# Turning softmax probabilities by VectorE's 32x32 transposes and a DRAM scratch in place of TensorE, in a fused attention and gated FFN kernel

## The chip, the cores and the metric

The kernel runs on one core of a Trainium2 chip. The metric is device time in microseconds, one execution; three runs are shown, and their median counts. Less is better. The profile is of one further execution, whose own time is given beside its span.

## What is computed

The input x is 8 sequences of 512 tokens with 512 features, fp32. The outer lines below are shortened from the reference; the inner ones are its own.

```python
s = attention(layernorm(x), W_Q, W_K, W_V, W_O, b_Q, b_K, b_V, b_O)   # causal, 16 heads of 128
g = silu(fp8_ffn(layernorm(x), L0_ffn_weight, L0_ffn_bias))           # one 512x512 layer, fp8-rounded
x = x + s * g
...
q = jnp.einsum('bpd,hde->bphe', x, W_Q) + b_Q
scores = jnp.einsum('bqhe,bkhe->bhqk', q, k) / ATTN_SCALE
scores = jnp.where(causal, scores, IGNORE)
attn = jax.nn.softmax(scores, axis=-1)
z = jnp.einsum('bkhe,bhqk->bqhe', v, attn)
out = jnp.einsum('bqhe,hed->bqd', z, W_O) + b_O
```

## The kernel before, in words

**Precision.** Every large product is made of three fp32r matmuls: each operand is split into a hi part (a rounding copy, by ScalarE) and a lo part (the rest, by VectorE or, for weights, GpSimd), and `product` (L310) adds hi*hi, hi*lo and lo*hi. So each result that is used as an operand passes through ScalarE and then VectorE on its way out of PSUM.

**Work.** The batch is taken in four groups of two sequences. Within a group the 16 heads are taken in eight pairs, so there are 32 pairs. A pair has four **units**, k = 0 to 3: sequence b = k // 2, head h = k % 2 of the pair; there are 128 units, and a unit is one head on one sequence. Its 512 queries are four tiles of 128, and of the keys only the causal part is computed, ten 128x128 blocks.

**What a unit does.** TensorE makes the scores (`scores`, L342) from q and k, which the unit before projected. VectorE adds the mask and takes the row extreme (L963), ScalarE takes exp with row sums (L577), VectorE takes the reciprocal (L967) and scales the rows (L971). TensorE turns the ten blocks (`turn_probs`, L351, transposes at L357) into the PSUM tensor that held the scores; ScalarE copies them out as pT_hi and pT_last (L600, L601), VectorE makes pT_lo (L991), and TensorE multiplies with v (`weigh_v`, L361) into z_ps. ScalarE and VectorE split z (L626, L1020), and `project_out` (L374) adds two heads at a time into two of the eight output tiles o.

**What sets the order.** Each engine's list is written by hand, in a `pair` function of its own (PE L427, ACT L569, DVE L950), and runs strictly in that order; semaphores tie the lists together. On TensorE the list of a unit is: scores(u), q of unit u+1, two o tiles of earlier z, k of unit u+1, the ten transposes, one half of v for a later unit (`project_v`), z of this unit. q and half of v share one PSUM bank (q_ps): q of the next unit waits for v_lo (L441), and v waits for q_lo (L482). In most pairs one unit also holds an FFN tile: VectorE rounds tokens to fp8 in six steps (`quantise`, L911), TensorE runs four bf16 matmuls (`ffn`, L383) into k_ps, and VectorE and ScalarE make the gate (L901, L549, L908).

**Queues.** SyncE issues the loads: raw weights for later heads, each waiting only for the tile that it overwrites to be free (`load_pair`, L248), and x for later groups (`load_x`). GpSimd makes the lo parts of the weights and finishes output tiles with its own queue (`finish`, L664).

## Time and profile before

| what | us |
|---|---|
| median of three runs (lowest, highest) | 2157.5 (2156.91, 2158.0) |
| the profiled execution, its own time | 2158.36 |
| its span in the trace | 2156.8 |
| TensorE busy | 2107.0 |
| VectorE busy | 1498.6 |
| ScalarE busy | 1045.5 |
| GpSimd busy | 433.2 |

The granted TensorE clock of the profiled execution is 0.992 of full speed. Matmuls overlap in the pipeline, so the spacing of two starts, and not a single duration, says what one costs. An operation's idle time is put down to what released it; a chain is followed back from the last instruction. DMA moved 100.84 MB, a mean of 47 GB/s.

### The profile page before, as it was taken

To read this page: it belongs to the slowest core of one execution; us is meant where nothing else is said; L and a number is where in the kernel's file an instruction comes from. 1 tells how busy PE (TensorE), PEld (TensorE's weight loads), DVE (VectorE), ACT (ScalarE), POOL (GpSimd) and SP (SyncE) were. 2 spreads that over 40 slices of the span, in tenths; PEclk is the share of its full clock that TensorE was granted. 3 is DMA by queue.
4 is the path that set the end of the run, shared out by engine and by line. 5 is a ranking of instruction groups with operands and counts; after the bars stand their busy time and mean duration, and the time that the engine had idled before them with its cause. 6 is when DMAs were issued, how large, how long until landed. Compare 5 with 4: busy or idle time off the path is not lost.

```text
span 2156.8 us, 36136 instructions
## 1 busy us (share of the span) xinstructions
PE 2107.0 (98%) x12101; PEld 1846.2 (86%) x12101; DVE 1498.6 (69%) x3145; ACT 1045.5 (48%) x2464; POOL 433.2 (20%) x281
## 2 busy tenths in 40 slices
PE   7999999999999999999999999999999999999998
PEld 7888878888888888888888888888888888888886
DVE  6877876766776666766676666667676667666676
ACT  3555534444545444544544544544445445445443
POOL 2111101110531110111152111111125211111013
PEclk9999999999999999999999999999999999999999
DMA  4022021010320100110131101001112111100101
GB/s 157 36 83 88 19 70 40 29 37 22 122 65 29 39 19 29 39 39 29 44 103 57 39 30 38 24 25 39 39 49 77 32 38 39 39 29 29 47 2 59
DMA packets 123527, 100.84 MB, mean 47 GB/s; under 512 B 4384, under 2 KB 102736, under 8 KB 123472
## 3 DMA queue, kind: packets, MB, share of 16 engines
q1 hardware_dynamic: 118992, 85.50, 12.7%
q0 software_dynamic: 4480, 14.68, 2.0%
q8 instruction: 25, 0.41, 0.1%
q14 instruction: 30, 0.25, 0.0%
HBM read 91.77 MB, written 8.39 MB: 46 GB/s over the span
## 4 chain that ended last, share of the span: by engine, by line
PE 87%; DVE 7%; issue 3%; ACT 2%; DVEq 0%; DMA 0%; ACTq 0%
PE q_ps L312 10%; PE q_ps L314 10%; PE q_ps L313 10%; PE scores_ps L357 6%; PE o_ps L312 5%; PE o_ps L314 5%; PE o_ps L313 5%; PE k_ps L312 5%; PE k_ps L313 5%; PE k_ps L314 5%; PE z_ps L312 3%; PE scores_ps L313 3%; PE scores_ps L312 3%; PE scores_ps L314 3%; PE z_ps L314 3%; PE z_ps L313 3%
## 5 line engine op out<-in xcount | busy, mean ns | idle before, releaser
L577 ACT ACTIVATE probs<-probs,least 128x128 f32<-128x128 f32 (+3 forms) x512 | 281.9, 552 | 189.3 <-DVE least L963 189.3
L312 PE MATMUL q_ps<-wv_hi,xT_hi 128*128 128x256 f32 x1024 | 301.8, 295 | 2.0 <-DVE q_lo L790 1.6
L971 DVE TENSOR_SCALAR probs<-probs,rowinv 128x128 f32<-128x128 f32 (+3 forms) x512 | 294.6, 640 | 4.6
L314 PE MATMUL q_ps<-wv_hi,xT_lo 128*128 128x256 f32 x1024 | 291.1, 284 | 0.0
L313 PE MATMUL q_ps<-wv_lo,xT_hi 128*128 128x256 f32 x1024 | 291.0, 284 | 0.0
L645 POOL TENSOR_TENSOR wo_lo<-raw_o,wo_hi 128x1024 fp32r<-128x1024 f32 x32 | 76.6, 2395 | 947.9 <-ACT wo_hi L513 947.9
L524 ACT ACTIVATE k_first<-k_ps,bias 128x128 f32<-128x128 f32 x128 | 47.0, 367 | 428.8 <-PE k_ps L314 428.8
L645 POOL TENSOR_TENSOR wqk_lo<-raw_qk,wqk_hi 128x1024 fp32r<-128x1024 f32 x64 | 153.9, 2404 | 485.1 <-ACT wqk_hi L505 485.1
L963 DVE CUSTOM_DVE_ANT_0 probs<-scores_ps,mask 128x128 f32<-128x128 f32 (+3 forms) x512 | 219.7, 485 | 5.7 <-issue 5.3
L312 PE MATMUL o_ps<-wo_hi,z_hi 128*128 128x512 f32 x512 | 203.8, 398 | 3.1 <-DVE z_lo L1020 1.7
L312 PE MATMUL k_ps<-xT_hi,wqk_hi 128*128 128x512 f32 x512 | 201.2, 393 | 5.2 <-DVE ffn_wT L896 5.2
L314 PE MATMUL o_ps<-wo_hi,z_lo 128*128 128x512 f32 x512 | 202.8, 396 | 0.0
L313 PE MATMUL o_ps<-wo_lo,z_hi 128*128 128x512 f32 x512 | 202.4, 395 | 0.0
L314 PE MATMUL q_ps<-xT_hi,wqk_lo 128*128 128x512 f32 x512 | 200.9, 392 | 0.0
L313 PE MATMUL k_ps<-xT_lo,wqk_hi 128*128 128x512 f32 x512 | 200.7, 392 | 0.0
L313 PE MATMUL q_ps<-xT_lo,wqk_hi 128*128 128x512 f32 x512 | 200.7, 392 | 0.0
L314 PE MATMUL k_ps<-xT_hi,wqk_lo 128*128 128x512 f32 x512 | 200.5, 392 | 0.0
L312 PE MATMUL q_ps<-xT_hi,wqk_hi 128*128 128x512 f32 x512 | 199.8, 390 | 0.6 <-DVE v_lo L796 0.6
L312 PEld LDWEIGHTS q_ps<-wv_hi,xT_hi 128*128 128x128 f32 x1024 | 197.8, 193 | 2.4 <-issue 1.8
L790 DVE SCALAR_TENSOR_TENSOR k_lo<-k_ps,bias,k_hi 128x512 fp32r<-128x512 f32 x128 | 95.9, 749 | 147.4 <-ACT k_hi L525 147.4
L313 PEld LDWEIGHTS q_ps<-wv_lo,xT_hi 128*128 128x128 f32 x1024 | 198.0, 193 | 0.0
L314 PEld LDWEIGHTS q_ps<-wv_hi,xT_lo 128*128 128x128 f32 x1024 | 197.4, 193 | 0.0
(124 smaller groups left out, 4797.3 us busy)
## 6 DMA issues: line engine op xcount, KB each, us to landing
raw_qk<-in_L_attn_W_Q_dram SPq DMA_DIRECT2D x64, 256.0 KB, 2.8
raw_qk<-in_L_attn_W_K_dram SPq DMA_DIRECT2D x64, 256.0 KB, 3.1
raw_v<-in_L_attn_W_V_dram SPq DMA_DIRECT2D x32, 512.0 KB, 3.6
raw_o<-in_L_attn_W_O_dram SPq DMA_DIRECT2D x32, 512.0 KB, 3.3
xn<-in_L_attn_x_dram SPq DMA_DIRECT2D x8, 1024.0 KB, 7.2
xres<-in_L_attn_x_dram POOLq DMA_DIRECT2D x28, 256.0 KB, 3.1
out_dram<-xres POOLq DMA_DIRECT2D x28, 256.0 KB, 2.3
gate<-in_L_attn_x_dram SPq DMA_DIRECT2D x6, 1024.0 KB, 5.5
```

The source lines that it names most:

```text
L312: nc.tensor.matmul(ps, left_hi, right_hi, start=first, stop=False, skip_group_check=True)
L313: nc.tensor.matmul(ps, left_hi, right_lo, start=False, stop=False, skip_group_check=True)
L314: return nc.tensor.matmul(ps, left_lo, right_hi, start=False, stop=last, skip_group_check=True)
L357: last = nc.tensor.transpose(scores_ps[:, at:at + P], probs[:, P_AT[i] + j * P:P_AT[i] + (j + 1) * P], ident[:])
L524: nc.scalar.activation(qk_first[i][:], qk_ps[i][:, 0:P], ACT.Identity, bias=column)
L577: e = nc.scalar.activation(probs[:, cols], probs[:, cols], ACT.Exp, bias=least[:, i:i + 1], scale=-1.0, accum_out=rowsum[:, i:i + 1])
L645: nc.gpsimd.tensor_tensor(lo, raw, hi.bitcast(F32), ALU.subtract).then_inc(done, 1)
L790: nc.vector.scalar_tensor_tensor(qk_lo[i][:], qk_ps[i][:], bias[:, ds(hd + i * HEADS, 1)], qk_hi[i][:].bitcast(F32), ALU.add, ALU.subtract ...
L963: nc.vector.tensor_tensor_reduce(probs[:, cols], scores_ps[:, S_AT[i]:S_AT[i] + (i + 1) * P], mask[:, (TT - 1 - i) * P:], -SCALE, BIG, ALU ...
L971: ins = nc.vector.tensor_scalar(probs[:, cols], probs[:, cols], rowinv[:, i:i + 1], None, ALU.mult)
```

## The change

Unit u's scaled probabilities no longer go to TensorE. ScalarE scales the rows (Copy with rowinv as scale), VectorE's transpose turns each 32x32 block within its group of 32 partitions into the SBUF tile `turned`, and SyncE moves the blocks between partition groups: one store of 640 KB to the scratch `turned_rows` in DRAM and, when that has landed, four loads of 160 KB, each for 32 partitions, back into `turned` (runs of 1,280 bytes). ScalarE and VectorE split `turned` in the next unit, after exp (`split_turned`, `rest_turned`), and TensorE takes z of unit u in unit u+1, between k and v. So `turned` is used again in each unit, and there is one of it. `pT_hi`, `pT_lo` and `pT_last` are now laid out by four blocks of 32 queries; `weigh_v` reads them with strides and writes z_ps in runs of 32 columns. Only the last unit is still turned by TensorE.

Around this, the lists are reordered: where h = 0 the two o tiles stand at the end of a unit on TensorE and their additions at the end of VectorE's list; the FFN matmuls stand behind scores; the quantise steps stand behind z_lo on VectorE; scores waits for `max_done` of the unit before. The raw W_O shares the buffer of the raw Q and K weights of head 1, and SyncE issues every weight load behind a unit's store and loads. The diff, cut to its core:

```diff
-PT_AT = [0, 4 * P, 7 * P, 9 * P]
-PT_PIECES = [(0, 4 * P), (4 * P, 9 * P)]
-PT_LAST = slice(PT_AT[3], P_COLS)
+B = 32
+QB = P // B
+PT_AT = [0, 4, 7, 9]
+PT_BLOCKS = 10
+PT_SPLIT = 9
+PT_PIECES = [(0, 4), (4, PT_SPLIT)]
+TURNS = [(0, 0, 1), (1, 0, 2), (2, 0, 2), (2, 2, 1), (3, 0, 2), (3, 2, 2)]
...
+    turned_rows = nc.dram_tensor("turned_rows", [P, QB * PT_BLOCKS * B], F32).ap()
...
-        raw_o = sb("raw_o", [2, D])
...
+        raw_o = raw_qk[1][:].rearrange("p a k e -> p a (k e)")
...
+        turned = sb("turned", [QB, PT_BLOCKS, B])
+        pT_hi, pT_lo = sb("pT_hi", [QB, PT_SPLIT * B], F32R), sb("pT_lo", [QB, PT_SPLIT * B], F32R)
+        pT_last, v_last = sb("pT_last", [QB, B]), sb("v_last", [GB, 2 * E])
...
+            def turn(n, k):
+                u = held(sp, n * 4 + k)
+                wait_apart(sp, turned_done, u + 1)
+                sp.dma_start(turned_rows, turned[:].rearrange("p a x c -> p (a x c)")).then_inc(turned_stored, 16)
+                wait_apart(sp, turned_stored, u * 16 + 16)
+                for b in range(QB):
+                    rows = turned_rows.rearrange("(a k) (b c) -> k a b c", a=QB, b=QB)[:, :, b, :]
+                    sp.dma_start(turned[b * B:(b + 1) * B].rearrange("p a x c -> p a (x c)"), rows).then_inc(turned_loaded, 16)
+            def pair(n, early=False, next_group=None, last=False):
+                coming = [held(sp, head(n + 1, h)) for h in range(2)]
+                for k in range(4):
+                    if not (last and k == 3):
+                        turn(n, k)
+                    if early and n == 1 and k == 0:
+                        sp.wait_ge(x_turned, GT)
+                        sp.wait_ge(first_peaks, 2)
+                        sp.dma_start(xn[:, 0:FFN_KT, :], ffn_rows).then_inc(ffn_loaded, 16)
+                    if early and n == FFN_PAIR and k == 2:
+                        sp.wait_ge(ffn_quant, 1)
+                        for b in range(GB):
+                            load_x(b, GT + b * TT)
+                    if k == 2 and not last:
+                        wait_apart(sp, wo_lo_done, n + 1)
+                        load_qk(1, coming[1])
+                        if not (isinstance(n, int) and n == PAIRS - 2):
+                            wait_apart(sp, wv_lo_done, n + 2)
+                            load_v(held(sp, head(n + 2, 0)))
+                    if k == 3 and not last:
+                        if not (isinstance(n, int) and n == PAIRS - 2):
+                            wait_apart(sp, wqk_lo_done, n * 2 + 3)
+                            load_qk(0, held(sp, head(n + 2, 0)))
+                        wait_apart(sp, wqk_lo_done, n * 2 + 4)
+                        load_o(coming[0])
...
-            def turn_probs(u):
-                pe.wait_ge(probs_done, u + 1)
...
+            def turn_last_probs(u):
+                pe.wait_ge(scaled, u * TT + TT)
...
-                    cols = slice(PT_AT[j], PT_AT[j + 1])
-                    product(z_ps[:, j * P:SEQ], v_hi[:, b, j, h * E:(h + 1) * E], v_lo[:, b, j, h * E:(h + 1) * E],
-                            pT_hi[:, cols], pT_lo[:, cols], j == 0, False)
-                last = nc.tensor.matmul(z_ps[:, SEQ - P:SEQ], v_last[:, b, h * E:(h + 1) * E], pT_last[:],
+                    right_hi, right_lo = (p[:, :, PT_AT[j] * B:PT_AT[j + 1] * B].rearrange("p a (i c) -> p a i c", c=B)
+                                          for p in (pT_hi, pT_lo))
+                    product(z_blocks[:, :, j:, :], v_hi[:, b, j, h * E:(h + 1) * E], v_lo[:, b, j, h * E:(h + 1) * E],
+                            right_hi, right_lo, j == 0, False)
+                last = nc.tensor.matmul(z_blocks[:, :, TT - 1, :], v_last[:, b, h * E:(h + 1) * E], pT_last[:],
...
-                    turn_probs(u)
...
+                    if not (first and k == 0):
+                        owner, pb, ph = (n, (k - 1) // 2, (k - 1) % 2) if k > 0 else (n - 1, 1, 1)
+                        weigh_v(u - 1, pb, ph, owner * 4 + 2 * pb + 2)
...
-                    weigh_v(u, b, h, n * 4 + 2 * b + 2)
...
+                    if h == 0 and not (first and k == 0):
+                        out_tiles()
...
+            turn_last_probs(4 * n - 1)
+            weigh_v(4 * n - 1, 1, 1, (n - 1) * 4 + 4)
...
+            def split_turned(u):
+                act.wait_ge(turned_loaded, u * (16 * QB) + 16 * QB)
+                nc.scalar.activation(pT_last[:], turned[:, :, PT_SPLIT, :], ACT.Copy)
+                for c0, c1 in PT_PIECES:
+                    nc.scalar.activation(pT_hi[:, :, c0 * B:c1 * B], turned[:, :, c0:c1, :].rearrange("p a x c -> p a (x c)"),
+                                         ACT.Copy).then_inc(pT_hi_done, 1)
...
+                    if not begin:
+                        split_turned(u - 1)
...
+                    if more:
+                        next_head = head(n + 1, 0) if k == 3 else head(n, (k + 1) % 2)
+                        split_qk(0, u + 1, next_head)
+                    act.wait_ge(inv_done, u + 1)
+                    for i in range(TT):
+                        cols = slice(P_AT[i], P_AT[i] + (i + 1) * P)
+                        nc.scalar.activation(probs[:, cols], probs[:, cols], ACT.Copy,
+                                             scale=rowinv[:, i:i + 1]).then_inc(scaled, 1)
...
+            def rest_turned(u):
+                for piece, (c0, c1) in enumerate(PT_PIECES):
+                    dve.wait_ge(pT_hi_done, u * 2 + piece + 1)
+                    nc.vector.tensor_tensor(pT_lo[:, :, c0 * B:c1 * B], turned[:, :, c0:c1, :].rearrange("p a x c -> p a (x c)"),
+                                            pT_hi[:, :, c0 * B:c1 * B].bitcast(F32), ALU.subtract).then_inc(pT_lo_done, 1)
...
+            def turn(u):
+                if not (isinstance(u, int) and u == 0):
+                    dve.wait_ge(pT_lo_done, u * 2)
+                for i, j, count in TURNS:
+                    if j == 0:
+                        dve.wait_ge(scaled, u * TT + i + 1)
+                    keys = probs[:, P_AT[i] + j * P:P_AT[i] + (j + count) * P].rearrange("p (j b c) -> p j b c", b=QB, c=B)
+                    at = [PT_AT[j + m] + i - j - m for m in range(count)]
+                    step = at[1] - at[0] if count == 2 else 1
+                    block = turned[:, :, at[0]:at[0] + (count - 1) * step + 1:step, :].rearrange("p b j c -> p j b c")
+                    ins = nc.vector.transpose(block, keys)
+                ins.then_inc(turned_done, 1)
...
-                    dve.wait_ge(inv_done, u + 1)
-                    for i in range(TT):
-                        cols = slice(P_AT[i], P_AT[i] + (i + 1) * P)
-                        ins = nc.vector.tensor_scalar(probs[:, cols], probs[:, cols], rowinv[:, i:i + 1], None, ALU.mult)
-                    ins.then_inc(probs_done, 1)
+                    if not begin:
+                        rest_turned(u - 1)
                     more = not (last and k == 3)
                     if more:
                         next_head = head(n + 1, 0) if k == 3 else head(n, (k + 1) % 2)
                         rest_qk(0, u + 1, next_head)
-                    if not (first and k < 2):
+                    if early:
+                        beside(n, k, 0)
+                    if more:
+                        turn(u)
...
-                    if not (last and k >= 2):
-                        rest_v(1 if k < 2 else 0, h, n * 4 + 3 + k)
+                    if not begin:
+                        owner, pb, ph = (n, (k - 1) // 2, (k - 1) % 2) if k > 0 else (n - 1, 1, 1)
+                        rest_z(u - 1, head(owner, ph), pb, ph)
                     if front:
                         for t in range(2, TT):
                             rest_x(b, t, next_group * GT + b * TT + t + 1)
+                    if quantised is not None:
+                        quantise(quantised, range(0, 4))
+                    if not (last and k >= 2):
+                        rest_v(1 if k < 2 else 0, h, n * 4 + 3 + k)
+                    if quantised is not None:
+                        quantise(quantised, range(4, 6))
```

Three places show the order. In the rows, an operation is named with its output and inputs, its shape and the semaphores that it waits for.

TensorE, first unit of the last pair (k = 0), from the end of k's projection on; before:

```order
L313 MATMUL k_ps<-xT_lo,wqk_hi 128x512
L314 MATMUL k_ps<-xT_hi,wqk_lo 128x512
L357 MATMUL scores_ps<-ident,probs 128x128 [waits probs_done]
L357 MATMUL scores_ps<-ident,probs 128x128 x9
L312 MATMUL q_ps<-wv_hi,xT_hi 128x256 [waits qk_lo_done,xT_lo_done]
L313 MATMUL q_ps<-wv_lo,xT_hi 128x256
```

and with the change:

```order
L342 MATMUL k_ps<-xT_hi,wqk_lo 128x512
L340 MATMUL z_ps<-pT_hi,v_hi 128x4x4x32 [waits z_lo_done,v_lo_done,pT_lo_done]
L341 MATMUL z_ps<-pT_lo,v_hi 128x4x4x32
L342 MATMUL z_ps<-pT_hi,v_lo 128x4x4x32
L340 MATMUL z_ps<-pT_hi,v_hi 128x4x3x32
L341 MATMUL z_ps<-pT_lo,v_hi 128x4x3x32
L342 MATMUL z_ps<-pT_hi,v_lo 128x4x3x32
L340 MATMUL z_ps<-pT_hi,v_hi 128x4x2x32
L341 MATMUL z_ps<-pT_lo,v_hi 128x4x2x32
L342 MATMUL z_ps<-pT_hi,v_lo 128x4x2x32
L401 MATMUL z_ps<-pT_last,v_last 128x128
L340 MATMUL q_ps<-wv_hi,xT_hi 128x256 [waits qk_lo_done,xT_lo_done]
```

The ten transposes (L357) are gone, and z of the unit before stands between k and v.

TensorE, from the end of the second unit (k = 1) to the third, same pair: q_ps holds first half of v, then q of the next unit. Before, z stood between the last v matmul and scores:

```order
L314 MATMUL q_ps<-wv_hi,xT_lo 128x256
L312 MATMUL z_ps<-pT_hi,v_hi 128x512 [waits z_lo_done,v_lo_done,pT_lo_done]
L313 MATMUL z_ps<-pT_lo,v_hi 128x512
L314 MATMUL z_ps<-pT_hi,v_lo 128x512
L312 MATMUL z_ps<-pT_hi,v_hi 128x384
L313 MATMUL z_ps<-pT_lo,v_hi 128x384
L314 MATMUL z_ps<-pT_hi,v_lo 128x384
L312 MATMUL z_ps<-pT_hi,v_hi 128x256
L313 MATMUL z_ps<-pT_lo,v_hi 128x256
L314 MATMUL z_ps<-pT_hi,v_lo 128x256
L370 MATMUL z_ps<-pT_last,v_last 128x128
L344 MATMUL scores_ps<-k_first,q_first 128x128 [waits qk_lo_done]
```

With the change scores follow v at once, and q follows scores:

```order
L342 MATMUL q_ps<-wv_hi,xT_lo 128x256
L372 MATMUL scores_ps<-k_first,q_first 128x128 [waits qk_lo_done,max_done]
L340 MATMUL scores_ps<-k_hi,q_hi 128x256
L341 MATMUL scores_ps<-k_lo,q_hi 128x256
L342 MATMUL scores_ps<-k_hi,q_lo 128x256
L340 MATMUL scores_ps<-k_hi,q_hi 128x384
L341 MATMUL scores_ps<-k_lo,q_hi 128x384
L342 MATMUL scores_ps<-k_hi,q_lo 128x384
L340 MATMUL scores_ps<-k_hi,q_hi 128x512
L341 MATMUL scores_ps<-k_lo,q_hi 128x512
L342 MATMUL scores_ps<-k_hi,q_lo 128x512
L340 MATMUL q_ps<-xT_hi,wqk_hi 128x512 [waits v_lo_done]
```

So between v and the q that waits for v_lo there were z and scores, and now there are scores.

VectorE, the same pair, first unit, from the scaling or the reciprocal on; before:

```order
L971 TENSOR_SCALAR probs<-probs,rowinv 128x256
L971 TENSOR_SCALAR probs<-probs,rowinv 128x384
L971 TENSOR_SCALAR probs<-probs,rowinv 128x512
L790 SCALAR_TENSOR_TENSOR q_lo<-q_ps,bias,q_hi 128x512 [waits qk_hi_done]
L936 TENSOR_TENSOR acc<-o_ps,acc 128x512 [waits acc_ready,o_made] x2
L919 TENSOR_TENSOR quant_v<-xT_hi,xT_lo 128x512
L921 TENSOR_SCALAR quant_v<-quant_v,inv_xw 128x512 [waits quant_step]
L923 TENSOR_SCALAR quant_m<-quant_v 128x512 [waits quant_step]
L925 TENSOR_SCALAR quant_m<-quant_m 128x512 [waits quant_step]
L790 SCALAR_TENSOR_TENSOR k_lo<-k_ps,bias,k_hi 128x512 [waits qk_hi_done]
L991 TENSOR_TENSOR pT_lo<-scores_ps,pT_hi 128x512 [waits pT_hi_done]
L991 TENSOR_TENSOR pT_lo<-scores_ps,pT_hi 128x640 [waits pT_hi_done]
```

and with the change:

```order
L1060 RECIPROCAL rowinv<-rowsum 128x4 [waits exp_done]
L1017 TENSOR_TENSOR pT_lo<-turned,pT_hi 128x4x128 [waits pT_hi_done]
L1017 TENSOR_TENSOR pT_lo<-turned,pT_hi 128x4x160 [waits pT_hi_done]
L853 SCALAR_TENSOR_TENSOR q_lo<-q_ps,bias,q_hi 128x512 [waits qk_hi_done]
L1037 STREAM_TRANSPOSE turned<-probs 128x4x32 [waits scaled,pT_lo_done]
L1037 STREAM_TRANSPOSE turned<-probs 128x2x4x32 [waits scaled] x2
L1037 STREAM_TRANSPOSE turned<-probs 128x4x32
L1037 STREAM_TRANSPOSE turned<-probs 128x2x4x32 [waits scaled]
L1037 STREAM_TRANSPOSE turned<-probs 128x2x4x32
L853 SCALAR_TENSOR_TENSOR k_lo<-k_ps,bias,k_hi 128x512 [waits qk_hi_done]
L1023 SCALAR_TENSOR_TENSOR z_lo<-z_ps,bias,z_hi 128x512 [waits z_hi_done]
```

The scaling is gone, pT_lo (of the unit before) moved from behind k_lo to ahead of q_lo, and six transposes stand between q_lo and k_lo, each row's first waiting for ScalarE's `scaled`.

## Rows read from the trace of the kernel before

**Rows 1.** Page: busy us (share of span) by engine; the ending chain by line.

```profile
PE 2107.0 (98%) x12101; PEld 1846.2 (86%) x12101; DVE 1498.6 (69%) x3145; ACT 1045.5 (48%) x2464; POOL 433.2 (20%) x281
...
PE q_ps L312 10%; PE q_ps L314 10%; PE q_ps L313 10%; PE scores_ps L357 6%; PE o_ps L312 5%; PE o_ps L314 5%; PE o_ps L313 5%; PE k_ps L312 5%; PE k_ps L313 5%; PE k_ps L314 5%; PE z_ps L312 3%; PE scores_ps L313 3%; PE scores_ps L312 3%; PE scores_ps L314 3%; PE z_ps L314 3%; PE z_ps L313 3%
```

**Rows 2.** Chain of waits in time order: start us, us, what; steady stretch.

```profile
671.40 1.09 PE scores_ps L357 x10
687.26 1.09 PE scores_ps L357 x10
704.21 1.09 PE scores_ps L357 x10
```

**Rows 3.** Page, costliest groups: line, operation, shapes, count | busy us, mean ns | idle, releaser.

```profile
L577 ACT ACTIVATE probs<-probs,least 128x128 f32<-128x128 f32 (+3 forms) x512 | 281.9, 552 | 189.3 <-DVE least L963 189.3
...
L971 DVE TENSOR_SCALAR probs<-probs,rowinv 128x128 f32<-128x128 f32 (+3 forms) x512 | 294.6, 640 | 4.6
...
L963 DVE CUSTOM_DVE_ANT_0 probs<-scores_ps,mask 128x128 f32<-128x128 f32 (+3 forms) x512 | 219.7, 485 | 5.7 <-issue 5.3
```

**Rows 4.** Waits: engine, line, waited for: us in total, times, longest.

```profile
PE z_ps L312 <- DVE pT_lo L991: 19.8, 11, 2.3
```

**Rows 5.** Timeline of one steady unit (k = 1): start us, us, engine, line, operation.

```profile
601.68 0.40 PE L312 MATMUL k_ps<-xT_hi,wqk_hi 128*128 128x512 f32 x1
...
604.42 1.25 PE L357 MATMUL scores_ps<-ident,probs 128*128 128x128 f32 x10
...
605.42 0.36 PE L312 MATMUL q_ps<-wv_hi,xT_hi 128*128 128x256 f32 x1
...
606.55 1.41 DVE L991 TENSOR_TENSOR pT_lo<-scores_ps,pT_hi 128x512 fp32r<-128x512 f32 x2
...
608.38 0.39 PE L312 MATMUL z_ps<-pT_hi,v_hi 128*128 128x512 f32 x1
...
610.18 0.39 PE L344 MATMUL scores_ps<-k_first,q_first 128*128 128x128 f32 x2
...
611.98 0.39 PE L312 MATMUL q_ps<-xT_hi,wqk_hi 128*128 128x512 f32 x1
...
614.72 0.18 DVE L967 RECIPROCAL rowinv<-rowsum 128x4 f32<-128x4 f32 x1 [0.93 <-ACT probs L577]
```

**Rows 6.** Timeline, the first unit: v done, then scores, then q.

```profile
39.73 0.39 PE L344 MATMUL scores_ps<-k_first,q_first 128*128 128x128 f32 x2
...
40.84 0.69 DVE L796 TENSOR_TENSOR v_lo<-q_ps,v_hi 128x512 fp32r<-128x512 f32 x1 [2.94 <-ACT v_hi L531]
...
41.67 0.47 PE L312 MATMUL q_ps<-xT_hi,wqk_hi 128*128 128x512 f32 x1
...
41.98 0.40 PE L313 MATMUL q_ps<-xT_lo,wqk_hi 128*128 128x512 f32 x1
```

**Rows 7.** Timeline of ScalarE in a steady unit (k = 0).

```profile
655.75 0.37 ACT L524 ACTIVATE k_first<-k_ps,bias 128x128 f32<-128x128 f32 x1 [4.50 <-PE k_ps L314]
...
656.59 0.60 ACT L601 ACTIVATE pT_hi<-scores_ps 128x512 fp32r<-128x512 f32 x1
...
657.22 0.72 ACT L601 ACTIVATE pT_hi<-scores_ps 128x640 fp32r<-128x640 f32 x1
```

**Rows 8.** DMA issues: out<-in, queue, count, KB each, median us to landing.

```profile
raw_v<-in_L_attn_W_V_dram SPq DMA_DIRECT2D x32, 512.0 KB, 3.6
raw_o<-in_L_attn_W_O_dram SPq DMA_DIRECT2D x32, 512.0 KB, 3.3
xn<-in_L_attn_x_dram SPq DMA_DIRECT2D x8, 1024.0 KB, 7.2
...
gate<-in_L_attn_x_dram SPq DMA_DIRECT2D x6, 1024.0 KB, 5.5
...
out_dram<-xn SPq DMA_DIRECT2D x4, 256.0 KB, 2.0
```

**Rows 9.** Timeline of SyncE's queue: a second load issued behind another.

```profile
685.44 0.46 SPq L234 DMA_DIRECT2D raw_qk<-in_L_attn_W_K_dram  x1
```

235 lines of the change are left out of this document (118 added, 117 removed).

## The prediction

> **What bounds the kernel now.** I read the page first. TensorE is busy 98% of the span and VectorE 69%, ScalarE 48% [rows 1]; the chain that ended last runs mostly on TensorE, and the turning of probabilities (L357) is 6% of it. Then the chain in order of time [rows 2]: the ten transposes of a unit return every 15.86 us (671.40 to 687.26), or every 16.95 us in the unit that holds an FFN tile (687.26 to 704.21), and each set takes 1.09 us. The waits say what TensorE lacks: z waited 11 times for pT_lo, 19.8 us in all [rows 4]. Little else stops it, so a steady unit is the sum of its matmuls. One unit's timeline gives the stages [rows 5]: k 2.74 us (601.68 to 604.42), v 2.96 (605.42 to 608.38), z 1.80 (to 610.18), scores 1.80 (to 611.98). What shortens TensorE's list shortens the kernel, until a chain on other engines becomes longer than a unit.
>
> **The transposes go.** Of 128 units, 127 lose 1.09 us each [rows 2]: -138.4 us. The last unit keeps them. A unit is then 14.77 us, 15.86 with FFN.
>
> **The waits for pT_lo go.** z of unit u stands a unit later. Of the 11 waits two stand in the last pair, which has no v to cover z and stays short of cover. The other nine, at the mean of 1.8 us [rows 4], hold 16.2 us; they came where quantise steps stood ahead of pT_lo on VectorE, and the steps now stand behind z_lo. What is late next there is the maximum of the following unit, by those steps; its loop (below) has the FFN tile's extra time for that. I take -16.2, ends 0 and -16.2.
>
> **A new tight wait: v, scores, q.** Where h = 1, project_v now ends the unit, and the next unit's q (k = 0 and 2) may enter q_ps only after v_lo. Only scores, 1.80 us, lie between, where z lay there too. The first unit already has this order [rows 6]: scores begin at 39.73, v_lo runs from 40.84 to 41.53, q begins at 41.67. That is 1.94 us for the stage of 1.80, and the second q matmul follows after 0.31 where 2.74/12 = 0.23 is usual: 0.22 us lost. It comes 63 times more (32 times before k = 2, 31 before k = 0): +13.9 us, ends 0 and 20.
>
> **The way of the probabilities.** This is a loop through four engines: exp, split of the turned unit before, split of q, scaling, transposes, store, loads, and again split. I count from the start of scores. exp is done at 4.54 us (610.18 to 614.72) [rows 5]; v_lo holds VectorE in that unit as z_lo did before. The three copies over 1,280 columns take 1.35 us (656.59 to 657.94), and splitting q costs what splitting k does, 0.84 us (655.75 to 656.59) to the next start [rows 7]. Scaling covers the same 1,280 columns in four instructions; the nearest row is again those copies, so 1.5 us; the upper end is the four exps at 0.55, 2.2 us [rows 3]. The transposes cover 1,280 columns too. No row shows one; the four max passes over as many cost 4 x 0.485 = 1.94 us, the old scaling 4 x 0.64 = 2.56 [rows 3]. I take 1.94, of which only the last two, 512 columns, 0.8 us, follow the last scaling. So a unit's turn ends 1.35 + 0.84 + 1.5 + 0.8 + 0.1 of handing over = 4.6 us after exp, at 9.1.
>
> Then R, the trip through DRAM. The store is 640 KB: 256 KB land in 2.0 us, and 512 KB more cost 5.5 - 3.3 = 2.2 us [rows 8], so for 384 KB more 1.65, together 3.65. The four loads together are 640 KB: 3.3 + 0.55 = 3.85, plus three further issues at 0.46 [rows 9] = 5.25. With 0.3 for three handings over, R = 9.2 us; lower end 7.6, if issue and data overlap whole; upper 12.7, if the store takes the 5.5 of a megabyte and the loads 5.5 + 1.4. The loop closes if 4.6 + R is below 14.77, so R may be 10.1. At 9.2 the data are there at 18.3, which is 3.5 us into the next unit; exp there ends at 4.5, or about a microsecond sooner where no v_lo holds VectorE. I take **0 us**: the trip lies behind a unit of matmuls, but with 0.9 us to spare. If that cover is gone, each unit lasts 4.6 + R.
>
> **z's deadline.** Where h = 0, TensorE reaches z at 1.80 + 2 x 2.74 = 7.28 us, 7.5 with the wait for v_lo. pT_lo is ready at 4.54 + 1.35 + 0.75 (second of two in 1.41 [rows 5]) = 6.64. Cost 0; upper end, if both subtractions take twice as long from SBUF, 0.7 us in 64 units, 45 us. Where h = 1, two out tiles come ahead of z and leave 2.8 us more.
>
> **z's strided operands.** z reads four blocks and writes runs of 32 columns. No row shows such a matmul. Columns are the same: 0. Upper end: each further block pays a matmul's fixed part, which is 2 x 2.96/24 - 2.74/12 = 0.018 us [rows 5]; 27 such parts a unit are 0.49 us, 62 us in all.
>
> **VectorE and ScalarE in sum.** VectorE loses 2.56 and gains 1.94 us a unit [rows 3], and stays near 11 of 14.8 us. ScalarE gains 1.5 on 8.2 (1045.5/128 [rows 1]). Neither becomes the bound by its sum. rest_turned and the transposes now hold up q_lo and k_lo on VectorE; q_lo is done near 7.5, before v needs q_ps at 9.3, and k_lo near 9.7, five us before the next scores. TensorE's old waits for the FFN weight stay about what they are.
>
> **SyncE.** The store and four loads stand ahead of each weight load; these have most of a pair to land. x's 2 MB at three group borders go out behind unit 3, land in 7.2 us each when two run together [rows 8], and can delay the next store by some 4 us. The loop gives back 0.9 a unit and z with h = 1 has slack: +2 us a border, +6, ends 0 and 15. Start and tail: the first z waits for the trip where the first transposes waited for scaling; the last unit's scaling stands behind the split: 0, ends -5 and +5.
>
> **Sum.** The profiled execution took 2158.4 us, its span 2156.8 and 1.6 around it. 2158.4 - 138.4 - 16.2 + 13.9 + 6 = 2023.7. The median of the runs is 0.9 below the profiled execution: **2023 us**.
>
> A transpose takes 109 ns here in a row of ten [rows 2]. The Trainium skill (VectorE: DVE Perf Modes, The three transpose paths) puts a 128x128 transpose on TensorE at 390 ns, and VectorE's at 311 for 32x32 blocks only; the trace does not agree with the first. By that figure, an estimate, 1,270 of them would be 495 us and the time near 1667. Its rules (Rules for kernel authors) would leave a full transpose to TensorE where PSUM may be the destination, which speaks against this change.
>
> **Rivals.**
> *A part of the gain only.* By the chain, L357 is 6% of the span, 129 us and not 139; in units where VectorE is the chain, taking transposes away may only bare it, and the nine waits may move rather than go: 2158.4 - 129 + 13.9 + 6 - 0.9 = 2048. With z late or slow by the ends above, up to 2085. For it: VectorE's share of the waits; against: it loses work.
> *The trip through DRAM sets the unit (slower).* The mechanism is the loop above, its place SyncE's wait for the store and ScalarE's for the loads. It decides from R = 10.1; the kernel is slower than before when 4.6 + R passes 16.2, R = 11.6, since 127 units of 15.15 us leave 100 us outside them. At R = 12.7 a unit is 17.3 and the time 100 + 127 x 17.3 = 2297. For it: 0.9 us of margin on a sum of unseen transfers, and loads that fill 32 partitions at a time, which no row shows. Against: runs of 512 bytes (raw_v, 3.6 us) cost little more than runs of 2 KB (raw_o, 3.3) [rows 8], and these have 1,280. The Trainium skill (same page and section) warns that a plain DMA that transposes by strides can be 19 times slower than the chip's transposing one where the destination's innermost stride is large; here the destination is contiguous, and no run here shows the trap.
> *Nothing comes of it*: waits eat just what the transposes gave, 2158.
>
> **How the numbers follow.** Forecast 0.60, its own range 2003 to 2046 from the ends of its small terms; a part of the gain 0.22; the loop 0.14; nothing 0.04. The range 2000 to 2085 takes the first two. A measurement can tell 0.2% (4.3 us) from no change: faster 0.82, same 0.04, slower 0.14.
>
> **What would show it.** No L357 outside the last unit; TensorE still above 95%; a short wait of q for v_lo some 64 times; ScalarE's wait for the turned loads small; a unit of 14.8 to 15.1 us. A large wait of pT_last for a DMA, or of TensorE for pT_lo in most units, would make the forecast wrong; a z stage much above 1.80 us would show the strides; a lower granted clock behind new stalls would add to either.

## The result: 4% faster, and 48 us short of the forecast

| | before | after |
|---|---|---|
| median of the runs | 2157.75 us (4 runs) | 2071.2 us (2070.19 to 2073.65, 4 runs) |
| span of the profiled execution | 2156.8 us | 2070.2 us |
| granted clock of TensorE, mean | 0.992 | 0.984 |

The ratio is 0.9599, 95% interval 0.9582 to 0.9616. The forecast was 2023 us with a range of 2000 to 2085.

The page of the changed kernel: busy time of each engine, the chain that ended last by engine, three of the costliest groups, and the trip's transfers (KB each, median us from issue to landing). These answer to [rows 1] and [rows 3].

```profile
PE 1989.5 (96%) x10831; PEld 1709.1 (83%) x10831; DVE 1501.2 (73%) x3395; ACT 1277.6 (62%) x2976; POOL 454.8 (22%) x281
...
PE 75%; DVE 13%; issue 5%; ACT 5%; DMA 1%; DVEq 0%; SPq 0%; ACTq 0%
...
L646 ACT ACTIVATE probs<-probs,rowinv 128x128 f32<-128x128 f32 (+3 forms) x512 | 245.0, 555 | 0.0
...
L1037 DVE STREAM_TRANSPOSE turned<-probs 128x128 f32<-128x128 f32 x762 | 233.6, 367 | 0.0
L340 PE MATMUL q_ps<-xT_hi,wqk_hi 128*128 128x512 f32 x512 | 215.4, 421 | 4.2 <-DVE v_lo L859 4.2
...
turned_rows<-turned SPq DMA_DIRECT2D x127, 640.0 KB, 3.0
turned<-turned_rows SPq DMA_DIRECT2D x508, 160.0 KB, 3.4
```

TensorE's transposes of probabilities are gone and TensorE stays at 96%. But the chain that ended last runs on TensorE for 75% of the span only, VectorE has 13% of it, and 5% is "issue", time with nothing visible to wait for. The waits say more. The five largest of TensorE's in the changed kernel, where [rows 4] had one entry for z of 19.8 us in 11 times (us in total, times, longest):

```profile
PE z_ps L340 <- DVE pT_lo L1017: 17.0, 5, 6.7
PE o_ps L350 <- DVE acc L999: 15.5, 3, 5.2
PE k_ps L417 <- DVE xq L992: 13.8, 28, 1.9
PE q_ps L340 <- DVE v_lo L859: 4.8, 4, 2.4
PE z_ps L340 <- DVE pT_lo L1121: 4.6, 1, 4.6
```

z waits less often, and far longer: 6.7 us at 989.87, 6.2 at 1497.55. Next to it stands a wait that before took 2.8 us in all: three times 5.2 us for acc, ahead of the transposes of x in the last unit of each border pair (the pair that prepares the next group's x).

To see which stretch of the kernel gave what, I measure a pair (four units) from the start of its FFN matmuls to the start of the next pair's. The views by windows, of the changed kernel and then of the one before: the two pairs around the border between groups 1 and 2, a steady pair, and the end behind the last FFN matmul. Columns: us, then busy time and instructions by engine, granted clock, DMA share, GB/s.

```profile
core 0: us, PE busy (x) PEld busy (x) DVE busy (x) ACT busy (x) POOL busy (x), PEclk, DMA share, GB/s
961.69:1033.18 71.49, 64.47 (x349) 55.29 (x349) 47.45 (x109) 40.62 (x95) 10.64 (x5) 0.95 0.36 102
1033.18:1104.78 71.60, 64.66 (x348) 55.44 (x349) 53.63 (x109) 40.83 (x95) 42.11 (x40) 0.95 0.61 186
1104.78:1165.64 60.86, 60.49 (x332) 52.10 (x332) 43.34 (x101) 38.80 (x91) 12.72 (x7) 1.00 0.46 127
2008.85:2070.20 61.35, 46.82 (x213) 38.77 (x212) 39.10 (x76) 26.24 (x64) 17.18 (x17) 0.88 0.30 95
```

```profile
1015.58:1084.26 68.68, 66.70 (x391) 58.35 (x388) 48.96 (x100) 33.40 (x80) 16.03 (x12) 1.00 0.13 42
1084.26:1154.77 70.51, 67.93 (x388) 59.47 (x389) 50.48 (x101) 33.54 (x79) 37.80 (x37) 0.98 0.32 108
1219.46:1283.96 64.50, 64.50 (x375) 56.65 (x373) 42.81 (x92) 31.57 (x75) 9.60 (x4) 1.00 0.11 33
2099.66:2156.80 57.14, 47.04 (x234) 39.51 (x231) 37.79 (x78) 19.82 (x49) 17.31 (x17) 0.93 0.15 56
```

A steady pair went from 64.50 to 60.86 us, with TensorE busy in 60.49 of it. The two pairs at the border, 139.2 us before, are still 143.1, and TensorE is idle for 14 us of them at a granted clock of 0.95. That gives an account of the span. The last column prices each stretch as the forecast did (1.09 us a unit, 1.8 a wait removed, 0.22 a tight wait, 2 a border).

| stretch | before | after | change | forecast |
|---|---|---|---|---|
| start to the first FFN matmul (15 turned units) | 287.4 | 276.3 | -11.1 | -14.8 |
| the next three pairs | 203.5 | 185.6 | -17.9 | -17.2 |
| 24.5 pairs at the steady length | 1580.3 | 1490.8 | -89.4 | -96.0 |
| three borders, what they take beyond that | 28.5 | 56.2 | +27.6 | -4.8 |
| last FFN matmul to the end | 57.1 | 61.4 | +4.2 | -2.0 |
| sum | 2156.8 | 2070.2 | -86.6 | -134.8 |

Of the 48 us that the forecast was too low, the borders hold 32. Elsewhere it is within 7 us a stretch.

### The profile page after: what moved, and what is told of

Its sections match the earlier page's. It is cut to its first block, busy times and chain, and to the rows that moved or that the text cites. A ratio compares the mean times of both kernels' runs of the same rounds, so it can differ in the third digit from the quotient of the medians.

```text
span 2070.2 us, 36354 instructions
## 1 busy us (share of the span) xinstructions
PE 1989.5 (96%) x10831; PEld 1709.1 (83%) x10831; DVE 1501.2 (73%) x3395; ACT 1277.6 (62%) x2976; POOL 454.8 (22%) x281
## 4 chain that ended last, share of the span: by engine, by line
PE 75%; DVE 13%; issue 5%; ACT 5%; DMA 1%; DVEq 0%; SPq 0%; ACTq 0%
PE q_ps L340 10%; PE q_ps L342 9%; PE q_ps L341 9%; PE k_ps L340 5%; PE k_ps L341 5%; PE k_ps L342 5%; PE o_ps L340 4%; PE o_ps L342 4%; PE o_ps L341 4%; DVE quant_v L984 3%; PE z_ps L340 3%; PE z_ps L342 3%; PE z_ps L341 3%; PE scores_ps L340 2%; PE scores_ps L342 2%
## 5 line engine op out<-in xcount | busy, mean ns | idle before, releaser
L708 POOL TENSOR_TENSOR wqk_lo<-raw_qk,wqk_hi 128x1024 fp32r<-128x1024 f32 x64 | 170.0, 2656 | 534.3 <-ACT wqk_hi L543 534.3
L708 POOL TENSOR_TENSOR wo_lo<-raw_qk,wo_hi 128x1024 fp32r<-128x1024 f32 x32 | 78.2, 2445 | 928.2 <-ACT wo_hi L551 928.2
L1017 DVE TENSOR_TENSOR pT_lo<-turned,pT_hi 128x512 fp32r<-128x512 f32 x254 | 200.5, 822 | 72.1 <-ACT pT_hi L612 72.1
L646 ACT ACTIVATE probs<-probs,rowinv 128x128 f32<-128x128 f32 (+3 forms) x512 | 245.0, 555 | 0.0
L1037 DVE STREAM_TRANSPOSE turned<-probs 128x128 f32<-128x128 f32 x762 | 233.6, 367 | 0.0
L340 PE MATMUL q_ps<-xT_hi,wqk_hi 128*128 128x512 f32 x512 | 215.4, 421 | 4.2 <-DVE v_lo L859 4.2
L859 DVE TENSOR_TENSOR v_lo<-q_ps,v_hi 128x512 fp32r<-128x512 f32 x128 | 88.2, 689 | 172.2 <-ACT v_hi L569 171.7
L342 PE MATMUL o_ps<-wo_hi,z_lo 128*128 128x512 f32 x512 | 203.5, 397 | 0.0
```

The lines of the kernel that those rows point to most:

```text
L340: nc.tensor.matmul(ps, left_hi, right_hi, start=first, stop=False, skip_group_check=True)
L342: return nc.tensor.matmul(ps, left_lo, right_hi, start=False, stop=last, skip_group_check=True)
L646: nc.scalar.activation(probs[:, cols], probs[:, cols], ACT.Copy, scale=rowinv[:, i:i + 1]).then_inc(scaled, 1)
L708: nc.gpsimd.tensor_tensor(lo, raw, hi.bitcast(F32), ALU.subtract).then_inc(done, 1)
L859: nc.vector.tensor_tensor(v_lo[:, b, tiles, :], q_ps[:].rearrange("p (t e) -> p t e", t=2), v_hi[:, b, tiles, :].bitcast(F32), ALU.subtrac ...
L1017: nc.vector.tensor_tensor(pT_lo[:, :, c0 * B:c1 * B], turned[:, :, c0:c1, :].rearrange("p a x c -> p a (x c)"), pT_hi[:, :, c0 * B:c1 * B] ...
```

## The experiments

Times are medians of the timed runs; the kernel before, timed beside them, stood at 2158.4 to 2159.3 us. e2_store_twice has two runs and e2b_store_three one.

### Is the gain the transposes'? (e1_ten_back)

```diff
 # TensorE, in pair(), ahead of scores(u)
 pe.wait_ge(max_done, u * TT)
+keep_warm(10)      # ten 128x128 transposes of ident
```

The ten turn a constant, their results are not used.

> The changed kernel with ten 128x128 TensorE transposes per unit put back ahead of scores (127 units, results unused), everything else as changed. Theory (the forecast's first step): they lie wholly on the path, 127 x 1.09 = 138 us, so 2071 + 138 = 2209 us; that also says that all the rest of the change costs about 2209 - 2158 = +51 us. Rival: waits of TensorE absorb part of them, at the most the about 70 us of waits that stand ahead of scores, q, z and the FFN tile in the changed kernel: 2140 to 2190 us.

2164.31 us, ratio to before 1.0023 (1.0014 to 1.0033). So with transposes at this place everything else in the change costs 5.6 us, and leaving them out gives 93, not 138. The rival's range holds it. A steady pair is 64.34 us, 3.48 longer, where 4 x 1.09 = 4.36 were added: 0.88 us of waits disappear. Counted from start to start, 0.34 of them are the two tight waits of q for v_lo (scores and q together fall from 4.72 us to 4.55, as the transposes now cover v_lo), and 0.52 are a wait for xq that each steady pair of the changed kernel has ahead of its FFN matmuls (0.37 us of it visible as idle time). That wait is new, and its likely cause stands below, with pT_lo. At the borders and in the start the added work falls partly into waits too.

### Does the trip through DRAM fit in a unit? (e2_store_twice, e2b_store_three)

```diff
-sp.dma_start(turned_rows, turned[:]...).then_inc(turned_stored, 16)
-wait_apart(sp, turned_stored, u * 16 + 16)
+for again in range(2):                 # in the second kernel 3, and u * 48
+    sp.dma_start(turned_rows, turned[:]...).then_inc(turned_stored, 16)
+    wait_apart(sp, turned_stored, u * 32 + 16 + 16 * again)
```

> The changed kernel with the store of the turned probabilities to DRAM made twice, one after the other, ahead of the loads. The trip R of 6.5 to 7 us becomes about 10.3 (the store takes 3.0 us and its issue 0.35). Theory (the forecast's loop, a unit lasts 4.6 + R once that passes its length, now 15.2): 14.9 is just inside, 2071 to 2090 us. Rival: the trip is on the path already where FFN tiles or borders delay it: 2110 us or more.

> The same with the store made three times: R about 13.7 us. Theory: a unit lasts 4.6 + 13.7 = 18.3 us, 127 units and 100 us outside them: 2424 us, 2330 to 2480; ScalarE's wait for the turned loads becomes the largest of all. Rival: more of the loop lies beside other work than the forecast counted, and the time stays below 2250 us.

Twice: 2228.8 us, ratio 1.0318 (1.0289 to 1.0347); three times: 2588.6 us in one run. Both came out longer than expected: I had let the last load land with its issue. The first lies where its rival had it, but not for the rival's reason: ScalarE waits for the loads in 91 units, not at FFN tiles and borders alone. The timeline of the first, VectorE's transposes of one unit and ScalarE's first split of the turned tile in that turn and the next:

```profile
685.41 0.31 ACT L611 ACTIVATE pT_last<-turned 128x128 f32<-128x128 f32 x1 [2.27 <-DMA turned<-turned_rows]
...
688.50 1.81 DVE L1038 STREAM_TRANSPOSE turned<-probs 128x128 f32<-128x128 f32 x6
...
701.59 0.31 ACT L611 ACTIVATE pT_last<-turned 128x128 f32<-128x128 f32 x1 [3.03 <-DMA turned<-turned_rows]
```

The loop closes in 16.18 us: 4.9 from the split to the end of the transposes (685.41 to 690.31), and R = 11.3 from there to the next split. With three stores a steady pair is about 77.4 us, a unit 19.35; the third store cost 3.1 us a unit. Taking one such store off R leaves an estimate of 8.2 us for the changed kernel, so its loop is 13.1 us in a unit of 15.2: 2.1 us to spare. ScalarE's wait for the loads shows the same from the other side: 2.8 us in all in the changed kernel, 219.8 with two stores, 572.4 with three. That the loop sets the unit from there is shown. One more store of 640 KB turned a 4% gain into a 3% loss.

In the changed kernel a unit's trip reads like this (ScalarE's four scalings, VectorE's six transposes, SyncE's store and four loads, ScalarE's next split, which waits for nothing):

```profile
677.70 1.92 ACT L646 ACTIVATE probs<-probs,rowinv 128x128 f32<-128x128 f32 x4
...
678.71 1.80 DVE L1037 STREAM_TRANSPOSE turned<-probs 128x128 f32<-128x128 f32 x6
...
680.61 0.35 SPq L260 DMA_DIRECT2D turned_rows<-turned  x1
683.68 1.76 SPq L264 DMA_DIRECT2D turned<-turned_rows  x4
...
689.78 0.29 ACT L610 ACTIVATE pT_last<-turned 128x128 f32<-128x128 f32 x1
```

### One part undone: scaling on VectorE (e8_scale_on_dve)

```diff
 # ScalarE
-act.wait_ge(inv_done, u + 1)
-for i in range(TT): nc.scalar.activation(probs[:, cols], ..., ACT.Copy, scale=rowinv[:, i:i + 1])
 # VectorE, ahead of turn(u)
+dve.wait_ge(inv_done, u + 1)
+for i in range(TT): nc.vector.tensor_scalar(probs[:, cols], ..., rowinv[:, i:i + 1], None, ALU.mult)
```

> The changed kernel with one part undone: the four scalings of a unit on VectorE again (from SBUF, ahead of the transposes), none on ScalarE. Theory: the four took 2.56 us on VectorE before; they stand between exp and the transposes, so the loop exp, transposes, trip grows by about 2.0 to 2.6 us from the 13.2 us that the two runs with repeated stores give back by extrapolation (16.3 - 3.07), to 15.2 to 15.8 us, just at the unit's 15.2; VectorE's list of a pair grows from 43.3 to 53.5 us of 60.9. So a steady pair of 61 to 63 us, and more at the borders, where VectorE is the chain: 2085 to 2150 us. Rival: VectorE's 27% of idle time takes it, 2065 to 2075 us.

2158.03 us, ratio 0.9994 (0.9984 to 1.0003): the whole gain is gone, 8 us beyond the upper end I had given. Without the transposes on TensorE, a steady pair is 63.7 us. The waits of TensorE and of ScalarE in this run show both ways in which it is lost, a loop that just reaches the unit (30 waits for the loads) and a VectorE that is late for everyone:

```profile
PE o_ps L350 <- DVE acc L994: 29.3, 6, 8.9
PE z_ps L340 <- DVE pT_lo L1012: 27.2, 29, 2.6
PE k_ps L417 <- DVE xq L987: 25.9, 28, 2.2
PE scores_ps L372 <- DVE k_lo L848: 20.2, 23, 1.1
...
ACT pT_last L610 <- DMA turned<-turned_rows: 48.2, 30, 2.7
```

The four scalings take 1.27 us in some units and 3.40 in others of this run (718.56, 702.05); the long ones lie where GpSimd works. So the move to ScalarE, which the forecast treated as a cost of 1.5 us in a loop, is what lets VectorE's transposes and the trip through DRAM pay.

### The tight wait of q for v_lo (e3_v_before_z, e7_no_jump_v_first)

```diff
 # TensorE, ScalarE, VectorE, in units with h == 1 outside borders, first and last pair
+project_v / split_v / rest_v
 weigh_v / split_z / rest_z
-project_v / split_v / rest_v
```

> The changed kernel with v ahead of z again in units with h = 1 (TensorE, ScalarE and VectorE), outside the group borders, the first and the last pair. Theory: the tight wait v, scores, q is worth 60 x 0.22 = 13 to 15 us, and it goes: 2056 to 2059 us, the mean of a q matmul back from 421 to about 392 ns. Rival: z then stands last in the unit with the z_lo subtraction behind it and the wait moves to out tiles or the next maximum: 2069 to 2075 us.

2101.66 us, ratio 0.9731 (0.9709 to 0.9752): 30 us slower than the changed kernel, outside both expectations. TensorE's wait for pT_lo rose from 17.0 to 46.6 us in 33 times, 0.78 us in almost every pair. ScalarE at the start of unit k = 2 says why:

```profile
774.33 0.69 ACT L623 ACTIVATE z_hi<-z_ps,bias 128x512 fp32r<-128x512 f32 x1 [1.12 <-PE z_ps L401]
774.92 1.05 ACT L556 ACTIVATE wo_hi<-raw_qk 128x1024 fp32r<-128x1024 f32 x1
775.87 1.05 ACT L552 ACTIVATE wv_hi<-raw_v 128x1024 fp32r<-128x1024 f32 x1
776.82 0.39 ACT L635 ACTIVATE probs<-probs,least 128x128 f32<-128x128 f32 x1
```

Two weight copies that used to stand on both sides of v's split now stand together behind z's, ahead of the exponentials, and z of that unit gets its pT_lo late. To test that, the second kernel (which also has the next experiment's edit) puts the split of W_O between v's and z's:

> The kernel of e4_no_jump (2054 us) with v ahead of z where h = 1 as in e3_v_before_z, but with ScalarE's split of W_O between the splits of v and z, so that only the split of W_V stands between z and the next exponentials. Theory: the 0.78 us wait of z in every pair of e3_v_before_z came from the two weight copies of 1.05 us ahead of the exponentials; without it the tight wait of q is saved, 0.44 us a pair and 0.2 more: steady pairs of 60.3 to 60.5 us, 2038 to 2044 us. Rival: z at the unit's end holds up the maximum by itself (z_lo ends 0.7 us ahead of it), z keeps waiting: 2054 us or more.

2054.91 us against 2054.07 without the reordering. The steady pair fell to 60.48 us as expected, 0.38 less than 60.86, so the two weight copies were the cause and a tight wait costs 0.19 us. Over the whole kernel nothing was left of it, where 2038 to 2044 us was expected: the start to the first FFN matmul grew by 7 us (274.6 to 281.6), and each border by about 1.

### The 7 us ahead of a border pair (e4_no_jump)

VectorE's instructions around the beginning of the border pair of group 1, and the DMA share beside them (last two columns share and GB/s), in the changed kernel:

```profile
976.66 0.69 DVE L859 TENSOR_TENSOR v_lo<-q_ps,v_hi 128x512 fp32r<-128x512 f32 x1 [2.22 <-ACT v_hi L569]
984.79 0.29 DVE L1052 CUSTOM_DVE_ANT_0 probs<-scores_ps,mask 128x128 f32<-128x128 f32 x1 [7.44 <-issue]
```

```profile
976.00:978.00 2.00, 2.00 (x12) 1.55 (x11) 0.69 (x1) 0.62 (x2) 0.00 (x0) 1.00 1.05 265
978.00:980.00 2.00, 2.00 (x10) 1.65 (x9) 0.00 (x0) 0.00 (x0) 0.00 (x0) 1.00 1.15 237
980.00:982.00 2.00, 2.00 (x10) 1.65 (x10) 0.00 (x0) 0.00 (x0) 0.00 (x0) 1.00 1.01 316
982.00:984.00 2.00, 1.16 (x6) 0.62 (x4) 0.00 (x0) 0.00 (x0) 0.00 (x0) 1.00 0.05 17
```

Scores were there, nothing held VectorE, and for 7.44 us it did nothing. It happens twice, both times where the loop over groups jumps back to its first instruction, and not ahead of group 1's border, where the loop is entered from above. The kernel before has the same wait at the same two places, 2.68 us long at 1036.77, with a DMA share of 0.00 to 0.02 beside it. The edit writes VectorE's loop out, so that there is no such jump:

```diff
-with eng.Fori(0, GROUPS - 1) as group:
-    pair(eng.snap(group * HP + (HP - 1)), next_group=eng.snap(group + 1))
+for group in range(GROUPS - 1):        # VectorE alone
+    pair(group * HP + (HP - 1), next_group=group + 1)
     with eng.Fori(0, HP - 1) as m: ...
```

> The changed kernel with VectorE's loop over groups written out three times, so that VectorE does not jump back to the border pair; same instructions otherwise. Theory: VectorE's two unexplained waits of 7 us ahead of the first maximum of a border pair are its instructions coming late after the jump back, and they go: 2071 less 12 to 16 us, 2055 to 2059 us, borders 2 and 3 as long as border 1. Rival: the data transfers alone delay the code, wherever it stands: the waits stay or move, 2068 to 2074 us.

2054.07 us, ratio 0.9513 (0.9492 to 0.9535), 17 us below the changed kernel. The same two instructions now, and of the page the queue that carries one part of the instructions (packets, MB, share). It had 37 packets in the changed kernel, but 30 in the kernel before, which jumps too, so the count by itself shows little:

```profile
974.33 0.69 DVE L866 TENSOR_TENSOR v_lo<-q_ps,v_hi 128x512 fp32r<-128x512 f32 x1 [2.22 <-ACT v_hi L576]
974.94 0.28 DVE L1059 CUSTOM_DVE_ANT_0 probs<-scores_ps,mask 128x128 f32<-128x128 f32 x1
...
q14 instruction: 29, 0.24, 0.0%
```

The wait is gone, z's wait for pT_lo falls from 17.0 to 3.5 us, and borders 2 and 3 become about as long as border 1 (12 to 13 us beyond two steady pairs, where they were 21.4 and 21.5). That the jump is the cause is shown. The Trainium skill (Runtime: NRT & Kernel Launch, Instruction fetch mechanics) says that a taken branch to code outside the two pages an engine holds makes it fetch the page by DMA before it goes on, and the trace agrees, 2.68 and 7.44 us in the two kernels and none without the jump. That the fetch is slower in the changed kernel because it stands behind the turned tile's and the weights' transfers is argued from the two shares alone; no run separates it. Two other runs that keep the jump do not agree with each other: in e8_scale_on_dve it cost 2.4 us, with a share of 0.02 in the microsecond ahead of the wait that rose to 1.04, in e2_store_twice 6.1 and 7.0 us, although the wait's first microsecond had a share of 0.07 and 0.05.

### The rest of the border (e5_adds_first, e6_no_jump_adds_k3, e9_border_order)

The first edit moves VectorE's additions of output tiles ahead of the four normalisations, the second ahead of the transposes in the last unit of a border pair, the third keeps that and reorders the unit:

```diff
 # e5, VectorE, h == 0 of a border pair
+add_tiles()
 for t in range(TT): normalise(...)
-add_tiles()
 # e6, VectorE, k == 3 of a border pair (on e4)
+add_tiles()
 turn(u); ffn_gate(gated)
-add_tiles()
 # e9, all three engines, k == 3 of a border pair (on e6)
-x 0, x 1, z, x 2, x 3, v
+z, x 0, x 1, v, x 2, x 3
```

> The changed kernel with VectorE's two additions of output tiles ahead of the four normalisations in the border pairs (h = 0) instead of behind them. Theory: TensorE's three waits of 5.2 us for acc ahead of the x transposes and part of the lost clock go: 2071 less 15 to 20 us, 2051 to 2056 us. Rival: VectorE's list up to the next unit's additions is as long as before, and the waits stay: 2069 to 2073 us.

2081.6 us, ratio 0.9641 (0.9618 to 0.9664), 10 us slower than the changed kernel and outside both expectations. In the first of the two units VectorE now waits 0.9 us for the output tiles, which end TensorE's unit, and only then normalises; the normalisations had filled that time. In the second the additions come without a wait and set GpSimd off, and the normalisations behind them take 3.59 us beside it in place of 1.91. The waits for acc became 21.7 us.

> The kernel of e4_no_jump (2054 us) with VectorE's two additions of output tiles in the last unit of a border pair put ahead of its transposes instead of behind them and the gate. Theory: the three waits of 5.1 us of TensorE for acc are VectorE's list being late, and they shrink by the transposes and the gate (1.8 + 0.6 = 2.4 us each): 2054 less 7, 2045 to 2049 us. Rival: the transposes, 1.3 us later, make the next unit's z late, or the wait has another cause: 2052 to 2056 us.

2062.32 us, ratio 0.955 (0.9528 to 0.9571), 8 us slower than e4_no_jump and outside both expectations. The wait for acc falls from 15.5 to 8.6 us, as theory had it, and a larger one for xT_lo takes its place, as VectorE reaches that later:

```profile
PE o_ps L357 <- DVE xT_lo L855: 17.4, 4, 5.6
...
PE o_ps L357 <- DVE acc L1006: 8.6, 3, 2.9
```

> The kernel of e6_no_jump_adds_k3 (2062 us; e4_no_jump 2054) with the last unit of a border pair in another order on TensorE, ScalarE and VectorE: z, x transposes 0 and 1, v, x transposes 2 and 3, in place of x transposes 0 and 1, z, x transposes 2 and 3, v. Theory: at the border TensorE waits for VectorE's list (acc, then xT_lo); with z and v to fill the waits a border gets 3 to 4 us shorter than in e4_no_jump: 2040 to 2046 us. Rival: VectorE's list is the length of the border, and whatever stands between, the waits only move: 2052 to 2062 us.

2055.27 us, ratio 0.9519 (0.9503 to 0.9535), the rival's case. No wait for acc is left, 16.4 us are for xT_lo. Three orders, and the wait only moves. That fits a border as long as VectorE's list, though no run shortens that list by itself. My theory that the order was at fault falls.

### Why VectorE is late there (e11_pool_after_pt_lo, e10_border_and_v_first)

One VectorE instruction is not what it was. The view by line, of pT_lo before and now (duration in ns, least, median and most):

```profile
L991 DVE TENSOR_TENSOR pT_lo<-scores_ps,pT_hi x256: 674/750/826, 49.1 to 2140.9; 128x512 fp32r<-128x512 f32 x128
```

```profile
L1017 DVE TENSOR_TENSOR pT_lo<-turned,pT_hi x254: 691/824/3047, 57.0 to 2043.2; 128x512 fp32r<-128x512 f32 x127
```

Before, the minuend came from PSUM, and 13 of the paired subtractions ran beside GpSimd's arithmetic at the same 1.41 us as the others. Now both operands come from SBUF. Alone a pair still takes 1.45 us, and that is why nothing of it shows in a steady pair; of the 12 that run beside GpSimd's arithmetic the mean is 2.78. The worst, 3.92 to 4.01 us, stands at each border, where GpSimd finishes the group's tiles (VectorE, then GpSimd beside it):

```profile
1039.44 3.92 DVE L1017 TENSOR_TENSOR pT_lo<-turned,pT_hi 128x512 fp32r<-128x512 f32 x2 [0.55 <-ACT pT_hi L612]
...
1039.74 1.12 POOL L745 COPY acc<-bO_all 128x512 f32<-128x512 f32 x1
...
1041.36 1.30 POOL L738 TENSOR_TENSOR acc<-acc,gate 128x512 f32<-128x512 f32 x1
```

The Trainium skill (SBUF — State Buffer, Who interferes with whom) states just this: a VectorE instruction with two SBUF inputs contends with a GpSimd instruction that reads SBUF, and one with at most one SBUF input does not, outside the modes in which it uses two ports. For pT_lo the trace agrees with both halves, 3.92 and 1.41 us.

pT_lo is not the only instruction that meets GpSimd. The second quantise step reads a single tile, from SBUF, and is slowed all the same; by that rule it would have to be in such a mode, which no view here shows. Behind z_lo, where the change puts it, it runs beside GpSimd's lo part of the weights in 28 of 32 tiles (the same view, before and now):

```profile
L921 DVE TENSOR_SCALAR quant_v<-quant_v,inv_xw x32: 485/487/3211, 277.2 to 2092.7; 128x512 f32<-128x512 f32 x32
```

```profile
L984 DVE TENSOR_SCALAR quant_v<-quant_v,inv_xw x32: 485/2512/2515, 270.9 to 2003.8; 128x512 f32<-128x512 f32 x32
```

These 2 us stand ahead of xq on VectorE's list, and TensorE waits for xq at just these 28 tiles and at none of the other four. So the step is the likely cause of the new wait in each steady pair; no run moves it to test that. The scaling of the kernel before had the same trouble: its four instructions took 1.28 us alone and 3.46 beside GpSimd, in 60 of the 128 units. On ScalarE, where the change puts it, the four take 1.9.

The kernel for a test of this joins the order of e9_border_order with v ahead of z in the steady pairs:

> The kernel of e9_border_order with v ahead of z where h = 1, as in e7_no_jump_v_first, but in steady pairs alone (not in the first four pairs, where e7_no_jump_v_first lost 6 us, the border pairs and the last). Theory: 0.38 us less in each of the steady pairs, 24 x 0.38 = 9 us, less 1 us a border: 6 to 9 us below e9_border_order. Rival: what it gives in the steady pairs is lost again at the borders: the same as e9_border_order within 3 us.

2047.41 us, ratio to before 0.9484 (0.9468 to 0.9499): 7.9 us below e9_border_order, as expected, and 24 us below the changed kernel. It is the fastest kernel of this study. On it, GpSimd was made to begin later:

```diff
 # GpSimd, in a border pair
 if group is not None:
+    pool.wait_ge(pT_lo_done, n * 8 + 6)      # in the last pair too
     finish(group, range(0, 2), again=not last)
 rest_wqk(1, n + 1)
```

> The kernel of e10_border_and_v_first (2047.4 us) with one wait added: in a border pair GpSimd begins the final multiplications and additions of the group's tiles only when the pT_lo subtractions of the pair's last unit are done. Theory: pT_lo reads two SBUF operands in the changed kernel and takes 3.9 us beside GpSimd's work where it takes 1.45 alone (before, with one operand in PSUM, 1.41 beside it and alone); so that pair of instructions falls to 1.45 and each of the three borders gets shorter by up to 2.5 us: 2040 to 2044 us. Rival: GpSimd's work only collides with the next pT_lo and xT_lo, or W_K's rest is late for q: 2046 to 2055 us.

2055.75 us, ratio 0.952 (0.9504 to 0.9536), slower by 8 us: the rival, just past the upper end of its range. But its timeline and waits show both halves apart:

```profile
1031.22 1.45 DVE L1052 TENSOR_TENSOR pT_lo<-turned,pT_hi 128x512 fp32r<-128x512 f32 x2 [0.55 <-ACT pT_hi L632]
```

```profile
PE q_ps L347 <- POOL wqk_lo L742: 18.9, 3, 9.0
...
PE o_ps L357 <- DVE xT_lo L883: 6.3, 3, 5.5
```

pT_lo at the border is back at 1.45 us and TensorE's waits for xT_lo fall from 18.1 to 6.3. GpSimd's rest of W_K, which stands behind the delayed work in its list, is then late for q by 18.9 us. Borders 2 and 3 come out as long as before, border 1 is 3.3 us longer, and the end behind the last FFN matmul 4.4. So GpSimd's work beside VectorE is the cause of 11.8 us of waits at the borders; that the borders would be that much shorter without it is not shown. A version that moves the rest of W_K ahead of the finishing work was not tried.

## Why the forecast was right and where it failed

The measured 2071.2 us lies inside the stated range, but outside the forecast's own, 2003 to 2046. It is held by the part that the rival *A part of the gain only* added, with a chance of 0.22. What that rival named is what the borders show: with the transposes gone VectorE's chain lies bare there, and waits move rather than go. Its sum is not what happened: it ended at 2048, and reached 2085 by a z that is late or slow by its strides, while the z stage came out shorter than before. That the range holds the result is in part luck.

- **The transposes go, -138.4.** A unit did lose its ten, and the unit of 14.8 to 15.1 us that the forecast named came out at 15.2. In a steady pair they are worth 4.36 us on TensorE's list and 0.88 less in time, 0.34 of that the tight waits, which the forecast had as its own term, and 0.52 a new wait for xq, which it had not. The 390 ns that the prediction set against the trace (the Trainium skill, VectorE: DVE Perf Modes, The three transpose paths) is the page's figure for bf16; these transposes are fp32, ten in a row, at 109 ns apiece.
- **The waits for pT_lo go, -16.2.** In the three pairs behind the first FFN matmul, yes (-17.9 for a forecast of -17.2). At the borders the removed waits of about 2 us gave way to waits of 5 to 7 us. That the quantise steps behind z_lo would do no harm was not right either: one of them takes 2.51 us there for 0.49, beside GpSimd.
- **The tight wait, +13.9.** Right in kind and size: 0.19 us apiece by e7_no_jump_v_first, for 0.22. That it can simply be undone is wrong: z ahead of v is what keeps z_lo, the weight copies and the next exponentials in time.
- **The loop through DRAM, 0.** Right: 13.1 us where the forecast had 4.6 + 9.2 = 13.8, R 8.2 for 9.2, and the margin 2.1 for 0.9. The two kernels with more stores show that the slower rival was a real mechanism at its named place. Its point of equal time, R = 11.6, was set too far out: at R = 11.3 the loop is 16.2 us and the kernel already 3% slower than before, as the stretches outside the steady pairs grow too (the start to the first FFN matmul from 287.4 us to 299.3).
- **z's deadline and strides, 0 and 0.** Right in a steady pair: z does not wait there, and its stage, 708.39 to 710.12, is 1.73 us for 1.80. But the forecast weighed pT_lo's new SBUF operand only as a steady price ("if both subtractions take twice as long from SBUF"). The price is 0.04 us alone and up to 2.6 beside GpSimd.
- **SyncE and the borders, +6: the step that failed.** It looked for the border's cost in x's loads delaying a store. ScalarE waited 2.8 us for loads in the whole kernel. The borders were to give 4.8 us back in all, and they cost 27.6. About 15 of that is VectorE's code arriving late behind the jump back, which the kernel before had at 2.68 us and the changed one at 7.44: borders 2 and 3, which have the jump, were 1.5 and 0.4 us longer than border 1 before and are 8.4 and 8.5 longer now. (Without the jump all three borders together take 17.9 us less; the kernel before was not run without it.) The rest, about 4 us a border, shows as TensorE's waits for VectorE's list. That the list is lengthened where pT_lo meets GpSimd is shown by e11_pool_after_pt_lo; how much of the 4 us that is, stays open. That TensorE's own transposes had been the cover explains little: with ten a unit back (e1_ten_back) the three borders still take 49.5 us beyond steady pairs, 7 less.
- **VectorE and ScalarE in sum, 0.** The sums held: VectorE is busy 1501.2 us for 1498.6, its six transposes 1.8 us a unit for 1.94. ScalarE's four scalings took 1.9 for 1.5. The old scaling's 2.56 us was a mean of two levels, 1.28 alone and 3.46 beside GpSimd.
- **Start and tail, 0.** The end behind the last FFN matmul grew by 4.2 us where its transposes should have made it 2 shorter. TensorE's waits there are 2.6 and 4.6 us for pT_lo (before 4.0 together), at a granted clock of 0.88 for 0.93. No experiment was made on it. The start missed by 3.7 us, also not taken apart.

## What to carry to other kernels

A gain on the bounding engine's list is counted from its steady stretch, but the rare stretches, where other engines' lists pile up, need their own sum: there waits fill the room that the removed work leaves. When an operand moves from PSUM to SBUF, look for what another engine does at that moment, not only at the instruction alone. And an "issue" wait at a loop's head that is nearly harmless before (2.68 us) can grow with a change (7.44 us here, beside fuller DMA queues); writing the loop out is a cheap test.

## What was not expected of the hardware

- A jump back over a long loop body cost VectorE 2.68 us beside idle DMA queues and 7.44 beside queues at a share of 1.0 to 1.15, and nothing where the code runs straight on. That the share makes the difference is not shown.
- The same subtraction of 128x512 pairs took 1.41 us with one operand in PSUM whether GpSimd worked or not, and with both in SBUF 1.45 alone, 2.78 in the mean of 12 beside GpSimd, 4.01 at worst. Instructions that read one tile from SBUF and write to SBUF were slowed as well: four normalisations took 1.91 us at 1021.95 in e4_no_jump and 3.59 at 1036.35 in e5_adds_first, the quantise step 0.49 alone and 2.51 beside GpSimd, the old scaling 1.28 and 3.46.
- A store of 640 KB and the four loads of it back, 32 partitions each, take about 8.2 us from the last transpose to the data being there, an estimate: 11.3 us with a second store, less the 3.1 that a third one added.
- The transposes of one unit, 1,280 columns of fp32 in 32x32 blocks, take VectorE 1.80 us in six instructions.
